# A rotary projection by batches and a channel attention in dense 64-wide tiles

### Which function is being tuned?

```python
# layer 1: 16 heads of 8
q = (x @ Wq.T).reshape(B, S, H, hd).transpose(0, 2, 1, 3)      # k and v likewise
q = layernorm(q, q_gamma, q_beta)                              # k likewise, over the 8 of a head
q = q * cos + rotate_half(q) * sin                             # k likewise
scores = scale * jnp.einsum('bhqd,bhkd->bhqk', q, k)
attn = jax.nn.softmax(jnp.where(mask, scores, -jnp.inf), axis=-1)
out = jnp.einsum('bhqk,bhkd->bhqd', attn, v)

# layer 3: 16 heads of 64, attention between the channels of a head
xn = _l2norm(x) * dim ** 0.5 * gamma
qkv = xn @ w_qkv                                               # q, k, v as (b, head, d, n)
q = _l2norm(q) * jnp.exp(temperature)
k = _l2norm(k)
sim = jnp.einsum('bhdn,bhen->bhde', q, k) * ATTEND_SCALE
attn = jax.nn.softmax(sim, axis=-1)
out = jnp.einsum('bhde,bhen->bhdn', attn, v)
out = out.transpose(0, 3, 1, 2).reshape(b, n, heads * dim_head) @ w_out
```

### What does the change do?

The rotary projection becomes a function of its own that works batch by batch: ScalarE takes the products out of PSUM and squares them, VectorE scales and reduces, GpSimd makes the turned half. The scaling by the inverse root (whiten) and the shift (displace) move into the attention, where VectorE does them for one batch, ahead of that batch's transposes. In the channel attention a head's product is a 64x64 tile at the partitions of its own half; the norms of q and k are summed by TensorE into rows of 32-wide column groups, turned by one transpose, and those of k are spread over the partitions by TensorE (spread); the square of k's side moves to GpSimd; the exponential takes scale and bias per partition, in 8 pieces. The output of a batch comes one step later, so that the pipeline has 21 steps.

```diff
+def rope_project_stage(nc, on, name, dram, heads, rstd, shift):
+
+
+
+
+    hd = D // heads
+    half = hd // 2
+    NB = 4
...
+        @block.tensor
+        def _(pe):
+            pe.wait_ge(S["w"], 16 * len(loads))
+            pe.wait_ge(S["centred"], 3)
+            for b in range(BATCH):
+                if b >= NB:
+                    pe.wait_ge(S["taken"], b - NB + 1)
+                for t in range(QT):
+                    tile = b * QT + t
+                    ins = nc.tensor.matmul(prod[b % NB][:, t, 0:3, :].rearrange("p j d -> p (j d)"),
+                                           on.xnT[:, tile * P:(tile + 1) * P], w[:, :], start=True, stop=True)
+                ins.then_inc(S["prod"], 1)
+
+        @block.scalar
+        def _(act):
+            for b in range(BATCH):
+                act.wait_ge(S["prod"], b + 1)
+                qk = prod[b % NB][:, :, 0:2, :].rearrange("p t j d -> p t (j d)")
+                if b >= 3:
+                    act.wait_ge(S["turned"], b - 2)
+                    act.wait_ge(S["scaled"], b - 2)
+                nc.scalar.activation(raw[b % 3][:, :, :, :].rearrange("p t j d -> p t (j d)"), qk, ACT.Copy)\
+                    .then_inc(S["raw"], 1)
+                nc.scalar.activation(on.v[:, b * QT:(b + 1) * QT, :], prod[b % NB][:, :, 2, :], ACT.Copy)\
+                    .then_inc(S["taken"], 1)
+                if b >= 2:
+                    act.wait_ge(S["var"], b - 1)
+                act.wait_ge(S["raw"], b + 1)
+                nc.scalar.activation(square[b % 2][:, :, :, :], raw[b % 3][:, :, :, :], ACT.Square)\
+                    .then_inc(S["square"], 1)
+            for n in range(2):
+                t = slice(n * TILES // 2, (n + 1) * TILES // 2)
+                act.wait_ge(S["eps"], n + 1)
+                nc.scalar.activation(var[:, t, :, :], var[:, t, :, :], ACT.Sqrt).then_inc(S["std"], 1)
+
+        @block.gpsimd
+        def _(pool):
+            pool.wait_ge(S["tables"], 3)
+            for n, wide in enumerate((direct, crossed, shift)):
                 for j in range(2):
-                    act.wait_ge(s_chain, 2 * j + 3)
-                    nc.scalar.activation(var[j][:, :, :], var[j][:, :, :], ACT.Sqrt).then_inc(s_act, 1)
+                    ins = nc.gpsimd.tensor_copy(wide[:, :, j, :, :],
+                                                tables[:, j, n, :, :].unsqueeze(2).broadcast_to([P, QT, heads, hd]))
+                ins.then_inc(S["wide"], 1)
+            pool.wait_ge(S["wide"], 2)
+
+            def turn(b):
+                pool.wait_ge(S["raw"], b + 1)
+                if b >= 2:
+                    pool.wait_ge(S["sum"], b - 1)
+                src, out, table = heads_of(raw[b % 3]), heads_of(turned[b % 2]), wide_of(crossed)
+                nc.gpsimd.tensor_tensor(out[:, :, :, 0:half], src[:, :, :, 1:hd:2], table[:, :, :, 0:half], ALU.mult)
+                nc.gpsimd.tensor_tensor(out[:, :, :, half:hd], src[:, :, :, 0:hd:2], table[:, :, :, half:hd], ALU.mult)\
+                    .then_inc(S["turned"], 1)
+
+            for b in range(BATCH):
+                turn(b)
+            pool.wait_ge(S["wide"], 3)
+
+        @block.vector
+        def _(dve):
+            dve.wait_ge(S["w"], 16 * len(loads))
...
+            def scale(b, k):
+                dve.wait_ge(S["raw"], b + 1)
+                if b == 0:
+                    dve.wait_ge(S["wide"], 1)
+                if b >= 2:
+                    dve.wait_ge(S["sum"], b - 1)
+                nc.vector.tensor_tensor(heads_of(scaled[k]), heads_of(raw[b % 3]), wide_of(direct), ALU.mult)\
+                    .then_inc(S["scaled"], 1)
+
+            def variances(b, k):
+                dve.wait_ge(S["square"], b + 1)
+                t = slice(b * QT, (b + 1) * QT)
+                nc.vector.tensor_reduce(var[:, t, :, :].rearrange("p t j h -> p t (j h)"), heads_of(square[k]), AX.X,
+                                        ALU.add).then_inc(S["var"], 1)
+
+            def total(b, k):
+                dve.wait_ge(S["scaled"], b + 1)
+                dve.wait_ge(S["turned"], b + 1)
+                t = slice(b * QT, (b + 1) * QT)
+                for j, z in enumerate((on.q, on.k)):
+                    ins = nc.vector.tensor_tensor(z[:, t, :], scaled[k][:, :, j, :], turned[k][:, :, j, :], ALU.add)
+                ins.then_inc(S["sum"], 1)
+
+            def inverse(b, k):
+                if b not in (BATCH // 2 - 1, BATCH - 1):
+                    return
+                n = b // (BATCH // 2)
+                t = slice(n * TILES // 2, (n + 1) * TILES // 2)
+                dve.wait_ge(S["var"], b + 1)
+                nc.vector.tensor_scalar(var[:, t, :, :], var[:, t, :, :], 1.0 / hd, LN_EPS, ALU.mult, ALU.add)\
+                    .then_inc(S["eps"], 1)
+
+            unrolled_pipeline([(scale, 0), (variances, 0), (inverse, 0), (total, 1)], BATCH)
+            for n in range(2):
+                t = slice(n * TILES // 2, (n + 1) * TILES // 2)
+                dve.wait_ge(S["std"], n + 1)
+                nc.vector.reciprocal(rstd[:, t, :, :], var[:, t, :, :]).then_inc(S["rstd"], 1)
+            dve.wait_ge(S["rstd"], 2)
...
+                pe.wait_ge(S["ready"], b + 1)
...
+            def whiten(b):
+                t = slice(b * QT, (b + 1) * QT)
+                for j, z in enumerate((on.q, on.k)):
+                    heads_of_z = z[:, t, :].rearrange("p t (h d) -> p t h d", d=hd)
+                    ins = nc.vector.tensor_tensor(heads_of_z, heads_of_z,
+                                                  rstd[:, t, j, :].unsqueeze(3).broadcast_to([P, QT, heads, hd]),
+                                                  ALU.mult)
+                ins.then_inc(S["whitened"], 1)
+
+            def displace(b):
+                t = slice(b * QT, (b + 1) * QT)
+                dve.wait_ge(S["whitened"], b + 1)
+                for j, z in enumerate((on.q, on.k)):
+                    ins = nc.vector.tensor_tensor(z[:, t, :], z[:, t, :],
+                                                  shift[:, :, j, :, :].rearrange("p t h d -> p t (h d)"), ALU.add)
+                ins.then_inc(S["ready"], 1)
+
+            whiten(0)
+            displace(0)
...
+                if batch_at(n, FILL_AT - 3) is not None:
+                    whiten(batch_at(n, FILL_AT - 3))
+                if batch_at(n, FILL_AT - 2) is not None:
+                    displace(batch_at(n, FILL_AT - 2))
...
+            def squares_k(i, k):
+                pool.wait_ge(S["tk"], i + 1)
+                if i:
+                    pool.wait_ge(S["norms"], i)
+                nc.gpsimd.tensor_tensor(sq_k[:, :, :], tk[k][:, :, :], w_k[:, :, :], ALU.mult).then_inc(S["sqk"], 1)
 
             def copy_x(i, k):
                 pool.wait_ge(S["out"], i)
                 pool.wait_ge(S["gram"], i * 2 + 2)
                 nc.gpsimd.tensor_copy(xT_b[:, :], xT[:, bass.ts(i, SEQ)]).then_inc(S["xTb"], 1)
 
-            unrolled_pipeline([(copy_x, 0)], BATCH)
+            unrolled_pipeline([(copy_x, 4), (squares_k, 1)], BATCH)
...
             def scores(i, k):
 
                 dve.wait_ge(S["simp"], i + 1)
+                dve.wait_ge(S["rk"], i + 1)
+                nc.vector.tensor_tensor(logit[:, :, :], pair_ps[:, :, 0:hd], rk[:, :, :], ALU.mult)\
+                    .then_inc(S["logit"], 1)
+                dve.wait_ge(S["logit"], i + 1)
+                nc.vector.tensor_reduce(top[:, :], logit[:, :, :], AX.X, ALU.max).then_inc(S["chain"], 1)
+                dve.wait_ge(S["chain"], i * 2 + 1)
                 dve.wait_ge(S["r"], i + 1)
-                for r in halves:
-                    ins = nc.vector.tensor_tensor(logit[r, :, :], pair_ps[r, :, r], rk[r, :, :], ALU.mult)
-                ins.then_inc(S["logit"], 1)
-                dve.wait_ge(S["logit"], i + 1)
-
-                def wide(a):
-                    return a[:, :].unsqueeze(2).broadcast_to([P, PAIRS, hd])
-
-                nc.vector.tensor_tensor(logit[:, :, :], logit[:, :, :], wide(rq), ALU.mult).then_inc(S["chain"], 1)
-                dve.wait_ge(S["chain"], i * 3 + 1)
-                nc.vector.tensor_reduce(top[:, :], logit[:, :, :], AX.X, ALU.max).then_inc(S["chain"], 1)
-                dve.wait_ge(S["chain"], i * 3 + 2)
-                nc.vector.tensor_tensor(logit[:, :, :], logit[:, :, :], wide(top), ALU.subtract).then_inc(S["chain"], 1)
+                nc.vector.scalar_tensor_tensor(top[:, :], top[:, :], -1.0, rq[k][:, :], ALU.mult, ALU.mult)\
+                    .then_inc(S["chain"], 1)
 
             def squares(i, k):
                 dve.wait_ge(S["tkq"], i + 1)
-                dve.wait_ge(S["norms"], i)
+                if i:
+                    dve.wait_ge(S["norms"], i)
                 nc.vector.tensor_tensor(sq_q[:, :, :].rearrange("p a b -> p (a b)"),
                                         tq_ps[:, :, :].rearrange("p a b -> p (a b)"),
```

(133 more changed lines are left out.)

127 lines of the change are left out of this document (72 added, 55 removed).

### Where does the old version spend its time?

How to read it: one execution, slowest core, us unless ns; L and a number is a source line. 1 busy time by engine, 2 the same in 40 slices (tenths; PEclk the granted TensorE clock), 3 DMA queues, 4 the chain that set the end, 5 groups by cost and what they waited for, 6 DMA issues and landing times. The chain is left out here.

```text
span 2451.6 us, 43851 instructions
## 1 busy us (share of the span) xinstructions
PE 1862.2 (76%) x17678; PEld 1330.3 (54%) x17678; DVE 1347.5 (55%) x2633; ACT 737.3 (30%) x1176; POOL 470.1 (19%) x525
## 2 busy tenths in 40 slices
PE   5498851699998686189994999999378886477994
PEld 2366530577766475157763666666266665254552
DVE  5455369666654101535544555555698886892433
ACT  1544221155551133124441232232233332002221
POOL 0122020133331533300000000000000000246883
PEclk9699876599995598579995999999688888688997
DMA  1000000000003353100002333332100000105554
GB/s 41 3 3 3 10 4 0 3 2 3 2 2 92 119 159 107 43 1 2 3 2 65 99 94 95 90 94 80 36 1 1 1 1 1 47 0 144 114 115 100
DMA packets 100213, 109.33 MB, mean 45 GB/s; under 512 B 19896, under 2 KB 67648, under 8 KB 99904
## 3 DMA queue, kind: packets, MB, share of 16 engines
q1 hardware_dynamic: 82880, 81.00, 11.4%
q0 software_dynamic: 17152, 25.75, 5.1%
HBM read 84.94 MB, written 21.77 MB: 44 GB/s over the span
## 5 line engine op out<-in xcount | busy, mean ns | idle before, releaser
L2526 DVE TENSOR_TENSOR f2e_prod<-f2e_upp,f2e_silu 128x512 f32<-128x512 f32 x136 | 94.0, 691 | 172.1 <-PE f2e_upp L2461 159.5
L2471 PEld LDWEIGHTS f2e_downp<-f_down,f2e_h 128*128 128x128 f32 x1088 | 142.6, 192 | 64.8 <-issue 61.8
L1509 DVE TENSOR_REDUCE a_tops<-a_top 128x6 f32<-128x768 f32 x128 | 122.6, 958 | 91.8 <-PE a_top L1342 91.8
L2499 ACT ACTIVATE f2e_silu<-f2e_gatep 128x512 f32<-128x512 f32 x136 | 81.2, 597 | 255.1 <-PE f2e_gatep L2457 255.0
L2457 PE MATMUL f2e_gatep<-xnT_sb,f_gate 128*128 128x512 f32 x272 | 141.8, 604 | 3.1 <-PEq L69 3.1
L2471 PE MATMUL f2e_downp<-f_down,f2e_h 128*128 128x128 f32 x1088 | 143.4, 275 | 0.5 <-DVE f2e_h L2537 0.5
L2461 PE MATMUL f2e_upp<-xnT_sb,f_up 128*128 128x512 f32 x272 | 140.0, 596 | 0.0
L1418 ACT ACTIVATE a_probs<-a_score 128x768 f32<-128x768 f32 x128 | 103.7, 810 | 110.8 <-PE a_score L1332 110.8
L1627 POOL MEMSET a_attn<- 128x1024 f32 x2 | 1.8, 952 | 649.9 <-POOLq L69 649.9
L1476 POOL TENSOR_SCALAR_AFFINE_SELECT a_probs<-a_probs 128x512 f32<-128x512 f32 x128 | 81.2, 634 | 215.3 <-ACT a_probs L1418 215.3
L829 DVE TENSOR_REDUCE a2a_tops<-a2a_top 128x6 f32<-128x768 f32 x64 | 61.4, 959 | 90.4 <-PE a2a_top L704 65.7
(11 more groups left out here) (503 smaller groups left out, 4810.7 us busy)
## 6 DMA issues: line engine op xcount, KB each, us to landing
f2e_weight<-f_rows SPq DMA_DIRECT2D x256, 128.0 KB, 3.0
f3e_w_gate<-in_f_gate SPq DMA_DIRECT2D x16, 256.0 KB
f3e_w_up<-in_f_up SPq DMA_DIRECT2D x16, 256.0 KB
f3e_w_down<-in_f_down SPq DMA_DIRECT2D x16, 256.0 KB
f1e_x<-f_sorted_x SPq DMA_DIRECT2D x24, 128.0 KB, 2.4
f_sorted_y<-f1e_y SPq DMA_DIRECT2D x24, 128.0 KB, 1.8
f_w<-in_f_w SPq DMA_DIRECT2D x1, 2048.0 KB, 7.9
f_sorted_x<-xn_sb SPq DMA_DIRECT2D x1, 2048.0 KB
```

Source lines behind the costliest of these rows:

```text
L1509: nc.vector.tensor_reduce(tops[:, :, lo:lo + 2].rearrange("p a c -> p c a"), banks.rearrange("p c (a k) -> p c a k", k=P), AX.X, ALU.max)\
L2471: ins = nc.tensor.matmul(down_ps[i % 2][:, t, :], h[n % 3][:, t * P:(t + 1) * P], w_sb["down"][:, q, :], start=(q == 0 and t == 0), stop=( ...
L2499: nc.scalar.activation(silu[n % 3][:, :], gate_ps[n % 2][:, :], ACT.Silu).then_inc(S["silu"], 1)
L2526: nc.vector.tensor_tensor(prod[n % 2][:, :], up_ps[n % 2][:, :], silu[n % 3][:, :], ALU.mult)\
```

### What were the times without the change?

| | |
|---|---|
| time, median of 3 runs | 2446.41 us (2444.54 to 2448.3) |
| the profiled execution, its own time | 2453.36 us |
| span of the profile | 2451.6 us |
| PE busy | 1862.2 us (76%) |
| DVE busy | 1347.5 us (55%) |
| ACT busy | 737.3 us (30%) |
| POOL busy | 470.1 us (19%) |

### Faster or slower?

New time over old: 0.9702, so faster.

The changed kernel takes 2367.7 us (median of 4 runs, 2363.55 to 2371.08) where the kernel before takes 2445.47 us (median of 4 runs; a fourth one, of 2431.68 us, has joined the three). The medians differ by 78 us. The ratio over all these runs is 0.9702, with a 95% interval of 0.9668 to 0.9737, so the kernel is 3.0% faster. The profiled execution of after spans 2369.3 us.

A forecast was written before the change was run, and what follows sets the result against it. The prediction took VectorE to bound both changed stages. A gain of 35 us in the rotary half and 65 us in the channel attention made 100 us off 2446, so 2346 us, with a range from 2300 to 2396 us.

The forecast's parts named there:

- VectorE bounds both stages: Rotary projection and channel attention: VectorE busy 80.8 of 92.5 us in the first and 86% in the second.
- The projection takes 48 us, 44 less: Rotary projection: 16 batches cost some 33 us, the start about 7, two reciprocals of 3.35 us stand at the end.
- slower rival: Small matmuls serial at low clock, step 25 us (+70 us), GpSimd slows projection to 35 us gain: 2480 us; slower chance 0.04.
- Scaling and shift come back in the attention for 9 us: Rotary attention: about 1.5 us of VectorE per batch, mostly hidden; 9 us charged, with the first batch's later start.
- The channel attention gains 65 us: Channel attention: a step falls from 20.3 to 15.5 us, 4.8 us less in some 13 to 14 steps.
- VectorE falls to 10 us and TensorE takes over at 15.5: Channel attention step: VectorE loses about 7.4 of some 17.4 us, then TensorE sets the step at 15.5 us.
- About 3 us of TensorE's 16.7 are lost to the mixing product at half pace: Channel attention step: mixing product takes 3.75 us against 1.95 for as many matmuls; at full clock TensorE works 13.6 us.
- Small tiles add up to 4 us of TensorE, less where they overlap: Channel attention step: spreading, split mix and column-group norms add up to 4 us, less where tiles in different quadrants overlap.
- The fear of the other side: Channel attention, within the slower rival: twice as many small matmuls run serially at low clock, step 25 us (+70 us).

### Why the prediction held in its range and missed in its terms

What was forecast was 2346 us, in a range from 2300 to 2396; 2367.7 us were measured, so the direction was right and 100 us of gain were 78. The main cause of the gain is that VectorE had been the engine in the way of two stages and was relieved in both. In the rotary projection its passes over all of q and k became a pipeline by batches shared with ScalarE and GpSimd; that half of the change alone takes the kernel from 2446.6 to 2411.3 us. That VectorE's relief is the reason there is read from its busy time (80.8 us of the stage before, 49.3 after); no run puts its work back. In the channel attention 5.9 us of VectorE's busy time left every step (16.7 to 10.8). With the squares of k's side, a 128x512 reciprocal and four 128x512 passes put on VectorE in every step (16.6 us busy again), and everything else of the change kept, the kernel took 2445.6 us, so that nothing of the gain was left.

**VectorE bounds both stages.** Right in the main. In the projection VectorE was busy for 80.8 of 92.5 us, and the stage fell to 57.4 us. In the channel attention its load fell from 86 to 68% and the step from 19.5 to 15.9 us. It was not full there before either: 16.7 us of 18.7 to 20.3, and at the end of the step that was read for the prediction it waited 2.7 us for TensorE's output product.

**The projection takes 48 us, 44 less.** The mechanism was right, the size too large: it takes 57.4 us, 36 less. The start and the two reciprocals at the end were as priced (7.6 us to the first scaling, 6.55 us for both reciprocals). The sixteen batches were priced at 33 us and took 42, 2.6 us each. VectorE's second add of 0.41 us takes 0.96 in most batches, while GpSimd multiplies, and the scaling of the variances takes 0.95 us twice. With a third buffer, so that GpSimd didn't have to wait for VectorE's last sum, the stage stayed at 57.7 us: the loss is the collision of the two engines, not the handshake. The prediction had this only in its slower rival, in which GpSimd slows the projection to a gain of 35 us; that part of the rival came about. The Trainium skill, "SBUF — State Buffer", section "Who interferes with whom", has the rule: GpSimd's SBUF port is VectorE's second one, an instruction of VectorE with two SBUF inputs contends with a GpSimd instruction that reads SBUF, and a reduction never does. By that rule, the trace agrees: the second add takes 0.96 us, beside the scaling (0.69 us) GpSimd's product takes 1.25 for 0.73, and the reduction keeps its 0.68 us.

**Scaling and shift come back in the attention for 9 us.** They cost less: the stage went from 317.0 to 320.5 us in the two profiles, and over all profiles with the new form it lies between 317.0 and 321.7. TensorE is busy for 91% of it, and VectorE had more than 100 us of idle time there.

**The channel attention gains 65 us.** This is the term that was mis-sized most: it gains 44 us between the kernels' medians (2411.3 with the rotary half alone, 2367.7 with both), and in the profiles the stage itself went from 345.4 to 307.9 us, 37.5 less. The old step was read from one pair of rows as 20.3 us, and the steady steps range from 18.7 to 20.3, with a mean of 19.5. With 15.9 us for the new one the gain of a steady step is 3.6 us and not 4.8. The first steps gain less (the very first interval 12.3 to 11.8 us), and outside of the fifteen intervals the stage is 4.7 us longer.

**VectorE falls to 10 us and TensorE takes over at 15.5.** The step came out at 15.9 us, but by luck. The 15.5 us were added up as TensorE's busy time, and TensorE is busy for only 12.7 us of a step at full clock, and for 14.1 to 14.3 of one with a phase at the low clock. The first part was nearly right: VectorE is busy for 10.8 us, and 1.4 of them come from two products that take 2.02 us beside GpSimd's square, where they took 0.60 before. A reciprocal of 3.35 us placed in its idle time ahead of the roots costs nothing that can be measured (2371.4 us). But TensorE alone doesn't set the step. The step closes through ScalarE: from the roots to the largest logits VectorE takes 9.4 us, from there to the next roots ScalarE takes 5.7, and together that is the step of 15.15 us. The same reciprocal placed behind the roots costs 17.3 us. One exponential in place of the eight saves 24.6 us (2343.1 us, in a kernel that leaves out their scale and bias). The prediction never priced ScalarE, whose exponentials went from 0.63 to 2.76 us a step. The Trainium skill, "ScalarE: Activation LUTs", section "What ACT_TABLE_LOAD costs", gives 186 ns and 0.833 ns a column for an activation with immediate scale and bias, 93 ns more for each that is read by partition, and an overlap of 93 ns between neighbours; an estimate from these figures is 8 times 332 ns and 93 ns, 2.75 us. The trace agrees with 2.76.

**About 3 us of TensorE's 16.7 are lost to the mixing product at half pace.** The loss is there and its size was not in the rows: 3.75 us against 1.95 is 1.8. The product took 2.6 to 3.8 us in the steady steps of before and takes 1.96 to 1.97 in all steady steps after.

**Small tiles add up to 4 us of TensorE, less where they overlap.** They took time away. The mix has 32 matmuls in place of 16 wide ones and takes 1.96 us, as long as 16 wide ones at full clock (1.95, the head products of before). The head products went from 1.95 to 1.15 us and the norms from 3.0 to 1.1; spreading adds 1.15 and the transpose 0.33. An estimate from these rows is 1.2 us less a step. The fear of the other side (twice as many small matmuls one after the other, 25 us a step) did not come true.

### What carries over to other kernels?

- Take the length of a pipeline's step from the mean over its steady steps, by one instruction that occurs once in each; one pair of rows can be off by the difference that is to be predicted.
- When the fullest engine is relieved, follow the next loop from result to result over all engines, and price the engine that nobody looked at. Here an engine at 60% (ScalarE) and one at 68% (VectorE) in series, with TensorE close behind, set the step. A forecast of the right length can come from the wrong engine, so compare the busy times too.
- Where work is put matters as much as how long it is: the same 3.35 us in each step cost 17 us behind a wait and nothing measurable ahead of it. Before work is moved from VectorE to GpSimd, look at what VectorE does at that time: here an add of 0.41 us took 0.96 beside a product of GpSimd, and two products 2.02 us for 0.60.

### What did the runs show of the hardware?

- **GpSimd and VectorE.** Two VectorE products of 128x128 took 0.60 us where GpSimd was idle, and 2.02 us where they fell on GpSimd's 2.36 us square, ending 0.4 us after it. A VectorE add of 0.41 us took 0.96 beside a GpSimd product. A reciprocal of 3.35 us and a reduction of 0.68 us, each with one input, kept their times beside GpSimd's products. In the projection GpSimd's wait of 0.43 us that the profile puts down to VectorE's sum of the batch before is there with a third buffer too (0.42), where the program no longer waits for that sum, so it isn't that semaphore.
- **Small tiles at half the time for one.** 32 matmuls in 64x64 tiles with 128 columns moving take 1.96 us, 61 ns for one; 16 of 128x128 with as many take 1.95 us, 122 ns for one. That is what two tiles working beside each other would give. With 64 columns moving, 32 of them take 1.15 us. The norms are 32 matmuls into tiles 32 wide and take about 1.1 us (two groups, the second beginning 0.46 us after the first). The norms of before took 3.0 us.

```profile
1860.40 0.65 PE L1927 MATMUL a_tqp<-a_sqq,a_one_of 128*32 128x128 f32 x16
...
1860.86 0.62 PE L1927 MATMUL a_tqp<-a_sqk,a_one_of 128*32 128x128 f32 x16
```

- **Steps with the same waits ran at different clocks.** In steps of after with a wait of 1.83 us ahead of the Gram product, the matmuls behind it ran now at the full clock (1.95 us for 16), now at the low one for a part (3.21 us); the window shows 0.94. With the wait at 1.15 us, in the kernel with one exponential, the granted clock was 1.00 and the steady steps were equal to within 0.4 us. The mix of before stood behind a wait of 1.93 us and took 2.6 to 3.8 us in every steady step; the mix of after waits 0.28 us in most and took 1.96 to 1.97. But with the reciprocal behind the roots the mix waited 2.17 us in six steps and took 1.96 us in two of them and 3.4 to 3.6 in four. So the length of this wait alone doesn't tell the clock of a given step, and what does isn't shown.
